# Gathers of the first two groups ordered by whether the source lies in the first 14 groups

## What was changed

Groups 0 and 1 get another form of list: 15 chunks hold the edges whose source lies in the first 14 groups, and 3 more chunks those whose source lies in the last two, 18 chunks and 29 pairs in all. The other 14 groups keep their form. The stores of the last two groups' tables count on a semaphore of their own. In layers 1 to 4 GpSimd waits for the first 14 tables, gathers the 15 early chunks of group 0 and of group 1, waits for the last two tables, gathers the 3 late chunks of each, and goes on with groups 2 to 15. For that, groups 0 and 1 have buffers of their own in layers 1 to 4 (in the space of the adjacency tiles), so groups 2 and 3 wait for the users of the buffers in the layer before. VectorE counts and places the two kinds of edges apart for the two groups.

```diff
-NE = 17
-SPAN = [(0, 5), (3, 9), (7, 13), (11, 17)]
-PAIRS = [(k, e) for k in range(UT) for e in range(*SPAN[k])]
-NPAIR = len(PAIRS)
-WIDE = max(hi - lo for lo, hi in SPAN)
-BATCHES = -(-NPAIR // UT)
...
+class Form:
+
+
+    def __init__(self, chunks, spans):
+        self.chunks, self.spans = chunks, spans
+        self.pairs = [(k, e) for k in range(UT) for lo, hi in spans[k] for e in range(lo, hi)]
+        self.npair = len(self.pairs)
+        self.batches = -(-self.npair // UT)
+        self.wide = max(hi - lo for tile in spans for lo, hi in tile)
+
+    def tiles_of(self, e):
+        return [k for k, c in self.pairs if c == e]
+
+    def first_of_tile(self, k):
+        return [t for t, _ in self.pairs].index(k)
+
+    def ends_of(self, k):
+        return self.spans[k][0][0], self.spans[k][-1][1] - 1
+
+    def in_tiles(self):
+        return [(j, k, e, (k, e) == (k, self.ends_of(k)[0]), (k, e) == (k, self.ends_of(k)[1]))
+                for j, (k, e) in enumerate(self.pairs)]
...
+HEADS = 2
+LAST = 2
+EARLY = 15
+BODY = Form(17, [[(0, 5)], [(3, 9)], [(7, 13)], [(11, 17)]])
+HEAD = Form(18, [[(0, 5), (15, 16)], [(3, 8), (15, 17)], [(6, 12), (15, 17)], [(9, 15), (16, 18)]])
+OLD_ROWS = N - LAST * UT * P
+IN_MAIN = HEAD.first_of_tile(UT - 1)
+NE = HEAD.chunks
+WIDE = max(BODY.wide, HEAD.wide)
+
+
+def form_of(g):
+    return HEAD if isinstance(g, int) and g < HEADS else BODY
+
+
+def heads_before(g):
+    return min(g, HEADS) if isinstance(g, int) else HEADS
+
+
+def chunks_before(g):
+    return g * BODY.chunks + heads_before(g) * (HEAD.chunks - BODY.chunks)
+
+
+def pairs_before(g):
+    return g * BODY.npair + heads_before(g) * (HEAD.npair - BODY.npair)
+
+
+def batches_before(g):
+    return g * BODY.batches + heads_before(g) * (HEAD.batches - BODY.batches)
+
+
+BUFFER_CHUNKS = chunks_before(NU) // 2
...
+        head_feat = adjq[:, :, :].rearrange("p r j -> p (r j)").bitcast(F32)[:, 0:2 * NE * TW].rearrange(
+            "p (a e c) -> p a e c", a=2, c=TW)
+        rest = HEAD.npair - IN_MAIN
+        unused = hid[:, NT // 2:, :].rearrange("p t c -> p (t c)")
+        rest_rows = unused[:, 0:rest * P]
+        rest_rows_f = rest_rows.rearrange("p (e i) -> p e i", i=P)
+        rest_rows_b = rest_rows.bitcast(BF16).rearrange("p (e i h) -> p e i h", i=P, h=2)[:, :, :, 1]
+        rest_mf = [unused[:, (rest + a * rest // 2) * P:(rest + (a + 1) * rest // 2) * P].bitcast(BF16) for a in range(2)]
...
+        def stored_of(g):
+
+            late = isinstance(g, int) and g >= NGR - LAST
+            return (last_stored, LAST * 16) if late else (table_stored, (NGR - LAST) * 16)
+
+        def all_gathered(l, i):
+
+            return i * (16 * BODY.chunks) + (l * BUFFER_CHUNKS + HEAD.chunks) * 16
+
+        def feat_of(l, g, b):
+            return (head_feat if l > 0 and form_of(g) is HEAD else feat)[:, b, 0:form_of(g).chunks, :]
+
+        def own_row(g, j, main, others):
+            return others[:, j - IN_MAIN, :] if form_of(g) is HEAD and j >= IN_MAIN else main[:, j, :]
+
+        def matrix(g, j, n=1):
+
+            if form_of(g) is HEAD and j >= IN_MAIN:
+                return rest_mf[g % 2][:, (j - IN_MAIN) * P:(j - IN_MAIN + n) * P]
+            return mf[g % 2][:, j * P:(j + n) * P]
...
             with sp.Else():
                 for n in (3, 4, 5):
-                    with sp.Fori(0, NGR) as g:
+                    with sp.Fori(0, NGR - LAST) as g:
+                        store_table(n, g)
+                    for g in range(NGR - LAST, NGR):
                         store_table(n, g)
                 with sp.Fori(0, NGR) as g:
                     store_result(g, Sparse)
-                sp.wait_ge(table_stored, NL * NGR * 16)
+                sp.wait_ge(table_stored, NL * (NGR - LAST) * 16)
+                sp.wait_ge(last_stored, NL * LAST * 16)
...
-            def gather(l, g):
+            def gather(l, g, chunks):
 
                 b = g % 2
-                if g >= 2:
-                    pool.wait_ge(gathered[b], (l * (NGR // 2) + g // 2) * 16 * NE)
-                    if SLOPE[l] is None:
-                        pool.wait_ge(sum_mm, l * NGR + g - 1)
-                    else:
-                        pool.wait_ge(fs_ready, gats_before(l) * NGR + g - 1)
+                rows = tables[l % 2] if l == 0 or chunks.stop > EARLY else tables[l % 2][0:OLD_ROWS, :]
+                for e in chunks:
+                    at = chunks_before(g) + e
+                    pool.indirect_dma_start(feat_of(l, g, b)[:, e, :], None, rows,
+                                            bass.IndirectOffsetOnAxis(ap=idx[:, at:at + 1], axis=0)).then_inc(gathered[b], 16)
+
+            def buffer_free(l, g):
+
+                pool.wait_ge(gathered[g % 2], (l * BUFFER_CHUNKS + (g // 2) * BODY.chunks + 1) * 16)
+                used_in, user = (l, g - 2) if l == 0 or g - 2 >= HEADS else (l - 1, g + NGR - 4)
+                if SLOPE[used_in] is None:
+                    pool.wait_ge(sum_mm, used_in * NGR + user + 1)
+                else:
+                    pool.wait_ge(fs_ready, gats_before(used_in) * NGR + user + 1)
                 pool.sem_inc(waited_pool, 1)
-                for e in range(NE):
-                    at = g * NE + e
-                    pool.indirect_dma_start(feat[:, b, e, :], None, tables[l % 2],
-                                            bass.IndirectOffsetOnAxis(ap=idx[:, at:at + 1], axis=0)).then_inc(gathered[b], 16)
-
-
-            pool.wait_ge(table_stored, 16 * NGR)
+
+
+            pool.wait_ge(table_stored, 16 * (NGR - LAST))
+            pool.wait_ge(last_stored, 16 * LAST)
             for g in range(NGR):
                 pool.wait_ge(lists_ready, g + 1)
-                gather(0, g)
+                if g >= HEADS:
+                    buffer_free(0, g)
+                gather(0, g, range(form_of(g).chunks))
             pool.wait_ge(flag_ready, 1)
             dense = pool.value_load(flag[0:1, 0:1])
             for l in range(1, NL):
                 with pool.If(dense):
                     pool.nop()
                 with pool.Else():
-                    pool.wait_ge(table_stored, 16 * NGR * (l + 1))
-                    pool.wait_ge(sum_mm, l * NGR)
-                    for g in range(NGR):
-                        gather(l, g)
+                    pool.wait_ge(table_stored, 16 * (NGR - LAST) * (l + 1))
+                    for g in range(HEADS):
+                        pool.wait_ge(gathered[g % 2], l * BUFFER_CHUNKS * 16)
+                        gather(l, g, range(EARLY))
+                    pool.wait_ge(last_stored, 16 * LAST * (l + 1))
+                    for g in range(HEADS):
+                        gather(l, g, range(EARLY, HEAD.chunks))
+                    for g in range(HEADS, NGR):
+                        buffer_free(l, g)
+                        gather(l, g, range(BODY.chunks))
...
-                dve.tensor_reduce(deg4, valid, AX, ALU.add).then_inc(deg_ready, 1)
+                if form_of(g) is HEAD:
+
+                    llink(dve.tensor_reduce(deg[:, n], valid, AX, ALU.add))
+                    llink(dve.tensor_scalar(valid, lst[:, :, 0:SLOTS], float(OLD_ROWS), None, ALU.is_gt))
+                    llink(dve.tensor_reduce(new4, valid, AX, ALU.add))
+                    dve.tensor_tensor(deg4, deg[:, n], new4, ALU.subtract).then_inc(deg_ready, 1)
+                else:
+                    dve.tensor_reduce(deg4, valid, AX, ALU.add).then_inc(deg_ready, 1)
...
-                    t, n = g * UT + k, (SPAN[k][1] - SPAN[k][0]) * P
-                    at = PAIRS.index((k, SPAN[k][0])) * P
-                    llink(dve.tensor_scalar(mtmp[:, 0:n], number[:, 0:n], startall[:, t:t + 1], None, ALU.is_ge))
-                    dve.scalar_tensor_tensor(out=mf[g % 2][:, at:at + n], in0=number[:, 0:n], scalar=endall[:, t:t + 1],
-                                             in1=mtmp[:, 0:n], op0=ALU.is_lt, op1=ALU.mult).then_inc(mf_ready, 1)
+                    t, spans = g * UT + k, form_of(g).spans[k]
+                    for c, (lo, hi) in enumerate(spans):
+                        starts, ends = ((startall, endall), (start_new, end_new))[c]
+                        n = (hi - lo) * P
+                        llink(dve.tensor_scalar(mtmp[:, 0:n], number[:, 0:n], starts[:, t:t + 1], None, ALU.is_ge))
+                        o = dve.scalar_tensor_tensor(out=matrix(g, form_of(g).pairs.index((k, lo)), hi - lo), in0=number[:, 0:n],
+                                                     scalar=ends[:, t:t + 1], in1=mtmp[:, 0:n], op0=ALU.is_lt, op1=ALU.mult)
+                        if c < len(spans) - 1:
+                            llink(o)
+                    o.then_inc(mf_ready, 1)
...
-                o = dve.tensor_scalar(st[:, b, e, :], iotab, rowi[:, bass.ds(g * NPAIR + e, 1)], None, ALU.is_equal)
-                if e == NPAIR - 1:
+                o = dve.tensor_scalar(st[:, b, e, :], iotab, rowi[:, bass.ds(pairs_before(g) + e, 1)], None, ALU.is_equal)
```

(68 more changed lines are left out.)

166 lines of the change are left out of this document (102 added, 64 removed).

## What the kernel has to compute

```python
def attention_layer(h, mask, W, ...):        # layers 0 and 1; 3 and 4 alike with other u, v
    Wh = h @ W
    e = leaky_relu(u + v.T + c, negative_slope=ALPHA)
    att = softmax(where(mask, e, NEG_INF), axis=1)
    return elu(att @ Wh)
# L0: h = ALPHA * x + (1 - ALPHA) * attention_layer(h, ...), twice; ho @ mlp_w + mlp_b
# L1: x1 = a @ x / deg; concatenate([x1, x]) @ weight + bias
# L2: softmax(where(edge, leaky_relu(...))) @ (x @ weight_w) + bias
# L3: elu(attention @ Wh)
x = _layernorm(x + L0(x, adj)); x = _layernorm(x + L1(x, adj))
x = _layernorm(x + L2(x, adj)); x = _layernorm(x + L3(x, adj))
```

## Where the time went without the edit

| | |
|---|---|
| median of three runs | 2455.73 us |
| profiled execution, its time | 2458.53 us |
| profiled execution, span | 2456.8 us |
| GpSimd busy | 1366.6 us (56%), of it indirect gathers (line 491) 1349.2 us, 1360 of them, mean 992 ns |
| gap from one gather to the next within a group | 0.30 us |
| TensorE matmul busy | 1671.7 us (68%) |
| VectorE busy | 1644.4 us (67%) |
| ScalarE busy | 945.9 us (39%) |
| granted TensorE clock, mean | 0.611 |
| gathers of layers 1, 2, 3, 4, first to last start | 862.8-1221, 1291.0-1632, 1668.6-2021, 2069.2-2422 us |

### Its profile

How to read it: one execution, slowest core, us unless ns; L and a number is a source line. 1 busy time by engine, 2 the same in 40 slices (tenths; PEclk the granted TensorE clock), 3 DMA queues, 4 the chain that set the end, 5 groups by cost and what they waited for, 6 DMA issues and landing times.

```text
span 2456.8 us, 39697 instructions
## 1 busy us (share of the span) xinstructions
PE 1671.7 (68%) x11942; PEld 1367.3 (56%) x11942; DVE 1644.4 (67%) x6960; ACT 945.9 (39%) x1265; POOL 1366.6 (56%) x1401
## 2 busy tenths in 40 slices
PE   4657877777775637888863666663788884666665
PEld 3324544445444536777753665563777773566655
DVE  2558898888888446777852445543777774667776
ACT  4567777777770023333321111111233231222332
POOL 2023425334254277777607777746777772777773
PEclk9767788878876556655655555555555555555555
DMA  9999999999991112222201222211222220222121
GB/s 332 303 371 419 409 402 404 407 395 396 407 405 20 20 27 31 35 33 34 32 11 28 36 35 35 35 25 26 33 34 34 35 34 16 30 35 33 31 34 23
DMA packets 133495, 336.81 MB, mean 137 GB/s; under 512 B 76589, under 2 KB 78637, under 8 KB 100462
## 3 DMA queue, kind: packets, MB, share of 16 engines
q1 hardware_dynamic: 89774, 286.41, 31.1%
q0 software_dynamic: 43520, 48.13, 13.0%
HBM read 321.03 MB, written 13.40 MB: 136 GB/s over the span
## 4 chain that ended last, share of the span: by engine, by line
DMA 30%; POOL 19%; issue 18%; PE 15%; DVE 12%; ACT 4%; SPq 1%; DVEq 1%; POOLq 0%; ACTq 0%
DMA adjq<-adj 23%; POOL arena L491 19%; PE ps L693 7%; DMA arena<-table,arena 6%; PE ps L544 4%; DVE arena L1401 2%; PE ps L559 2%; ACT arena L912 1%; PE ps L675 1%; PE ps L757 1%; SPq L395 1%; ACT arena L900 1%; DVE arena L1374 1%; DMA table<-tab 1%; ACT arena L923 1%
## 5 line engine op out<-in xcount | busy, mean ns | idle before, releaser
L491 POOL DMA_INDIRECT arena<-table,arena x1360 | 1349.2, 992 | 1055.5 <-issue 415.5
L693 PE MATMUL ps<-arena 128*128 128x66 f32 x3680 | 738.2, 396 | 223.1 <-DVE arena L1451 90.4
L693 PEld LDWEIGHTS ps<-arena 128*128 128x128 f32 x3680 | 726.1, 308 | 235.0 <-issue 195.7
L900 ACT ACTIVATE arena<-adjq 128x2048 bf16<-128x2048 int32 x256 | 489.0, 1910 | 211.8 <-DMA adjq<-adj 210.7
L923 ACT ACTIVATE arena<-arena 128x1408 f32<-128x1408 bf16 (+1 forms) x128 | 182.4, 1426 | 613.6 <-DVE arena L1374 313.0
L1374 DVE TENSOR_SCALAR arena<-arena 128x128 bf16<-128x128 bf16 x1472 | 361.8, 274 | 2.9 <-issue 2.9
L642 PE MATMUL ps<-arena 128*128 128x512 bf16 (+2 forms) x1792 | 332.7, 359 | 0.0
L642 PEld LDWEIGHTS ps<-arena 128*128 128x128 bf16 x1792 | 149.3, 119 | 188.1 <-issue 138.4
L675 PE MATMUL ps<-arena 128*128 128x48 bf16 x1472 | 69.7, 214 | 266.9 <-DVE arena L1401 266.8
L912 ACT ACTIVATE arena<-ps 128x512 bf16<-128x512 f32 (+1 forms) x288 | 150.9, 575 | 247.6 <-PE ps L757 247.5
L675 PEld LDWEIGHTS ps<-arena 128*128 128x128 bf16 x1472 | 61.8, 117 | 277.6 <-DVE arena L1401 212.0
(11 more groups left out here) (158 smaller groups left out, 1869.6 us busy)
## 6 DMA issues: line engine op xcount, KB each, us to landing
adjq<-adj SPq DMA_DIRECT2D x256, 1024.0 KB, 8.8
arena<-table,arena POOLq DMA_INDIRECT x1360
table<-tab SPq DMA_DIRECT2D x80, 138.0 KB, 3.5
arena<-x_turned SPq DMA_DIRECT2D x1, 2048.0 KB, 15.2
result<-nodes SPq DMA_DIRECT2D x16, 128.0 KB, 2.0
w<-weights SPq DMA_DIRECT2D x1, 346.8 KB
nodes<-x SPq DMA_DIRECT2D x1, 0.2 KB, 22.6
```

The source lines that it names most:

```text
L491: pool.indirect_dma_start(feat[:, b, e, :], None, tables[l % 2], bass.IndirectOffsetOnAxis(ap=idx[:, at:at + 1], axis=0)).then_inc(gathere ...
L693: mm = pe.matmul(ps[:, 6, k * TC:(k + 1) * TC], rows[:, j, :], edges(e), start=(e == SPAN[k][0]), stop=(e == SPAN[k][1] - 1))
L900: act.activation(ab[:, b, r * QC:(r + 1) * QC], adjq[:, r, :], ACT.Copy, accum_out=rs[:, bass.ds(t, 1), r]).then_inc(converted, 1)
```

## Measured

New time over old: 0.9697, so faster.

The changed kernel takes 2382.59 us (median of four runs, 2378.86 to 2385.37) where the kernel before takes 2456.86 us (median of four, one execution more than in the table of the time before); the ratio is 0.9697, with a 95% interval of 0.9679 to 0.9716. It is 74 us faster, and was predicted at 2367 us, within 2348 to 2398 us.

What follows compares the result with a forecast made beforehand. The prediction took GpSimd's gathers to set the pace from layer 1 on. Layer gains of 24 + 24 + 25 + 18 us, less 2 us for list work in layer 0, made 89 us: 2367 us, range 2348 to 2398 us.

Steps and rivals of the forecast that it cites:

- The advance of the gathers: Borders between layers: GpSimd starts once group 13's table is stored, so its gathers run about 100 us ahead in all.
- Its terms by layer: Gains at the end: layers 4 and 2 about 24 us each, layer 3 some 25 us, layer 1 some 18 us.
- Group 0 itself gains little: Start of layers 1 to 4: group 0's last three gathers stand behind 30 others; groups 1 to 15 must bring the gain.
- GpSimd stands still only where a layer begins: Kernel before: GpSimd waits only for the previous layer's last table, 194.2 us over four borders, 48.5 us each.
- VectorE's 92.3 us of idle time: Layer 4: waits for gathers in all 16 groups, so the layer should give its full shift, about 24 us.
- The way to a slower end: First two groups' turns and layer 0's list building outweigh the gain, layers 1 and 3 VectorE-bound: near 2462 us; slower 0.03.

## Looking back

### Why the prediction was right, and where it was 16 us off

**What made the kernel faster.** Before the change GpSimd stood still at the start of each of layers 1 to 4 until the last table of the layer before was stored, 194.2 us in all; now it starts when 14 of 16 tables are stored, and the four waits are 82.4 us. That is 111.8 us less. With all 16 tables awaited again and nothing else undone, the kernel took 2495.84 us, 1.0179 times the kernel before, where the changed kernel takes 0.9697 times: the whole gain hangs on the early start, and the rest of the change is a cost of 44 us. (Here and below, differences between kernels are those of their ratios to the kernel before, times its 2456.86 us; they are uncertain by 6 to 7 us.)

**The advance of the gathers was sized right.** The prediction took it from the time between the projections of group 13 and group 15, 26.6 and 31.9 us at two borders, and about 110 us in all; measured are 111.8 us. It also said that the 30 early gathers (the chunks of groups 0 and 1 whose sources lie in the first 14 groups) would outlast the wait for the last tables, and they did: no gather waited between the two parts.

**The cost that was mis-sized is what the new form does inside a layer.** The prediction charged 10 us for the eight new gathers. Its terms by layer took off some 9 us more, for layers 1 and 3, as these would come near the time that VectorE and TensorE need there and the first two groups' turns would be longer. That makes 19 us. The time from first to last gather grew by 42.1 us over the four layers. About 10 us of that are the gathers, and 30.5 us are three new waits of GpSimd, 10.65, 10.78 and 9.08 us in layers 1, 3 and 4, each before group 4. No such wait was in the sum. GpSimd had the 34 gathers of groups 2 and 3 done before group 2 was scaled, and the next buffer was group 2's. The early start did not cause these waits: with all 16 tables awaited and the rest of the change kept, they were 9.59, 9.74 and 9.41 us. They come with the order of the gathers and the longer first turns.

**"Group 0 itself gains little" was the right observation, and its consequence was missed.** As group 0's last three gathers stand behind 30 others, its edge scores begin only after 33 gathers of the layer instead of 17: in layer 3 that is 43.7 us after the first gather's start, where it was 23.7 us. The prediction expected the later groups to be worked off faster. But from group 0's edge scores to the scaling of group 2 there is a chain on TensorE, VectorE and ScalarE, with sums of 12.61 us for 29 pairs where the other groups' take 10.05 us for 23, and it starts when group 0 is whole, however early the layer began. Three runs bear this out, each changing one link. Fetching group 0's late chunks as soon as the last tables are in, with as many gathers, gave 2356.54 us, 24 us less than the changed kernel. Leaving the late pairs out of the sums of groups 0 and 1, which leaves part of the result uncomputed, gave 2361.44 us, 17 us less. Giving groups 2 and 3 buffers of their own as well gave 2365.22 us, 12 us less. And with all tables awaited, gathering group 0 whole before group 1 took the cost of the change from 44 us to 17 us (2479.27 us, ratio 1.0068), and the wait before group 4 was gone. So of the 44 us that the change costs beside its gain, 27 us are the order of the gathers, and this is the main part of what the prediction left out.

**By layers.** The prediction gave 18, 24, 25 and 24 us to layers 1 to 4 and -2 us to layer 0. From the ends of the last gathers in the traces they brought 10.1, 22.9, 22.2 and 14.5 us, and layer 0 came 3.3 us sooner (its last gather ended at 815.9 us), a difference no larger than that among kernels that share all of layer 0 (813.8 to 823.7 us). These 5 us against the forecast are luck, and without them the miss would be some 21 us instead of 16. Layer 2, which computes no scores and has short turns, gave its advance less about three gathers, near the forecast of two. Layer 1 was rightly named as near its own bound: VectorE now waits for gathers there only ahead of group 0. Yet the trace of the kernel before already had three waits of GpSimd within layer 1, of 2 to 3 us each before groups 12 to 14, where the prediction took it that GpSimd stands still only where a layer begins. Layers 4 and 1 are the miss, with 9.5 and 7.9 us. In layer 4 VectorE's 92.3 us of idle time was taken as room for the full advance, but slack spread over 16 groups does not make group 2's scaling come sooner, and GpSimd lost 9.08 us before it could fill group 4's buffer. With buffers of their own for four groups the time from that layer's first gather to its last one shrank by 9.5 us.

**The way to a slower end** that was named, longer turns and list building costing more than is hidden, had a real part in it: the form of the lists costs 17 us in the run with all tables awaited and group 0 gathered whole first. The list building in the stage that streams the adjacency cost nothing that the traces show: layer 0's gathers ended at 815.9 us, and at 819.3 us before.

**What stays open.** With all tables awaited and the order of the change, 44 us were measured, but the profiled spans of that kernel and of the kernel before differ by 27.4 us only. Its profiled execution was 8 to 12 us quicker than its other three, and where those lost it is not known. Of the 17 us for the form, the seven us beyond the gathers are about as large as their own uncertainty, and no run splits them between the 29 pairs and the lists.

### What to carry to other kernels

When a producer is allowed to start earlier, follow the first few items to the engines that consume them: what starts the consumers is the first complete item, and an item whose last piece is queued behind other items' pieces delays all that follow it. That delay is the price of the new order and comes with or without the early start: here the three waits of 9 to 11 us stood in the kernel that awaited all tables too. Slack of the consumers summed over a stage says how fast they can catch up, not whether they can start; compare, for the first buffer that is used again, when the producer reaches it and when its last reader is done. And order late pieces so that the first consumer is complete first: here that alone was worth 24 us, where four private buffers instead of two were worth 12 us.

### What the runs showed of the hardware

GpSimd's gathers of 128 rows were not of one length. Over layer 2 of the kernel before, 272 of them (by the profile's records, which end well before the rows have landed) were busy 259.4 us (954 ns each) while VectorE was busy 148.1 of 342 us; over layer 4, 271 took 269.7 us (995 ns each) while VectorE was busy 239.4 of 352 us. The view is that of windows over the kernel before (columns: window, its length, busy us of PE, PEld, DVE, ACT and POOL with counts, clock, DMA share, GB/s):

```profile
1291.00:1633.00 342.00, 206.87 (x914) 195.50 (x914) 148.09 (x787) 56.67 (x60) 259.38 (x272) 0.50 0.24 34
...
2070.00:2422.00 352.00, 219.83 (x1713) 200.48 (x1713) 239.38 (x1137) 97.41 (x164) 269.70 (x271) 0.50 0.21 32
```

The Trainium skill, "GPSIMD Engine Reference", section "1. Specifications", says that GpSimd shares its SBUF interfaces with VectorE and that the two contend for some kinds of VectorE instruction. The two layers of the kernel before point that way, but no run here isolated it, and the changed kernel does not keep the order: in its layer 3 a gather took 982 ns with VectorE busy 264.0 of 362.8 us, in its layer 4 it took 1006 ns with VectorE busy 256.0 of 367.7 us. So the cause stays open. It costs little: 41 ns a gather are some 11 us a layer.
